# Where a Newton iterate, a fake-quantized weight and a feed-forward tile's logits stand in the instruction order of a two-layer kernel

### Which function is being tuned?

```python
# x [16,128,128] (batch, time, channel), c [16,128]
x = x + attn(values_softmax_weighted(c, x))        # 16 heads of 8, attention over the 16 batch rows of a time step
x = x + ffn(c2(c, x))                              # c2: gelu(c @ Wp + bp) @ W_u + x @ W_e ("logits")
x = x + ssm(rnn(x, h0=c))                          # needs inv(V), V = v_re + i v_im; tanh RNN over 128 steps
x = x + inner_ffn(gru(x, h0=c))                    # GRU over 128 steps

def fake_quant_weight(w):                          # both weights of ffn, 128 x 512 each
    scale = max(abs(w)) / 127
    wq = clip(round(w / scale), -128, 127) * scale
    return w + (wq - w)
# ffn weight = fake_quant_weight(W) + 2 * (A, B low-rank product); exact gelu between the two
```

### What does the change do?

In the attention, `newton_x(n - 1)` on PE goes ahead of the transposes and scores, and its eviction on ACT ahead of the transposes' evictions; `newton_d(n)` on DVE goes from behind the softmax's subtraction to behind its maximum. The weight work on DVE is split by matrix and spread over other chunks. `ident`, `vmask`, `w_o` load on another queue with a semaphore of their own, `c2_w` loads ahead of the second group of x, and the condition's Gelu runs ahead of the first chunk's evictions. Newton's tables 1 to 3 are made on ACT instead of DVE. In the feed-forward, the logits of tile t + 1 are made in tile t, steps of the tile shift forward by one, and in a tick the feed-forward's Gelu stands behind the RNN's tanh; without a GRU step, `rnn_rest` comes early in the step on DVE.

```diff
 # PE, attention chunk
+                if back:
+                    newton_x(n - 1)
                 if back:
                     pe.wait_ge(s_exp, c)
...
                     attn_o(c - 2)
-                newton_x(n - 1)
                 if c == 0:
+                    newton_x(n - 1)
+                    element_logits(1)
                     qkv(1, 1)
...
-                if c == 0:
-                    element_logits(1)
 # PE, before the chunks
+            element_logits(0)
             pe.wait_ge(ld_att, ATT_LOADS)
             qkv(0, 0)
             newton_t(0)
             cond_sum(1)
             newton_x(0)
-            element_logits(0)
             newton_t(1)
+            pe.wait_ge(ld_id, ID_LOADS)
 # PE, feed-forward
-            return bank[(1, 0, 2, 3)[k]] if t == 0 else bank[2 + k % 2]
+            return bank[k] if t == 0 else bank[2 + k % 2]
...
-                if j == 0:
-                    ff_logits(t)
-                if 1 <= j <= FB:
-                    ff_fc(t, j - 1)
-                if j > FB:
-                    ff_proj(t, j - FB - 1)
-                if j == CT - 1:
-                    ff_proj(t, FB - 1)
+                if j < FB:
+                    ff_fc(t, j)
+                else:
+                    ff_proj(t, j - FB)
+                if j == CT - 2 and t + 1 < NT:
+                    ff_logits(t + 1)
...
             for k in range(2, FB):
                 ff_proj(0, k)
+            ff_logits(1)
 # ACT, attention chunk
+                newton_ev(n - 1)
                 if back:
                     act.wait_ge(s_pt, c)
...
-                newton_ev(n - 1)
...
+                if 2 <= c < 1 + len(NEWTON_SCALES):
+                    act.wait_ge(ld_id, ID_LOADS)
+                    act.activation(two_i[:, c - 1, :], ident[:, :], ACT.Copy,
+                                   scale=2 * NEWTON_SCALES[c - 1]).then_inc(n_tab, 1)
 # ACT, before the chunks
             cond_exp(0)
+            element_gelu()
...
             cond_exp(1)
-            element_gelu()
 # ACT, ticks
-                if 2 <= j < 2 + FB:
-                    ff_gelu(t, j - 2)
+                if 1 <= j < 1 + FB:
+                    ff_gelu(t, j - 1)
...
-                    if isinstance(k, int) and k < NT - 1:
-                        ff_step(k + 1, j)
                     if gru:
...
                         act.activation(r_hi[:, :], ps, ACT.Tanh, bias=b_rnn[:, 0:1]).then_inc(r_h16, 1)
+                    if isinstance(k, int) and k < NT - 1:
+                        ff_step(k + 1, j)
 # DVE, attention chunk
                     dve.tensor_reduce(pmax[:, :].rearrange("p (k h) -> p k h", k=2), sc, AX.X, ALU.max).then_inc(s_pmax, 1)
+                if back and front:
+                    newton_d(n)
...
-                if front:
+                if c == 0:
                     newton_d(n)
...
-                if 8 <= c < 13:
-                    weights_quant(c - 8)
-                if c in (NCH - 3, NCH - 2):
-                    weights_eff(c - NCH + 3)
+                if c == 9:
+                    weights_quot(0)
+                    weights_quot(1)
+                    weights_round(0)
+                if c == 10:
+                    weights_round(1)
+                    weights_clip(0)
+                if c == 11:
+                    weights_clip(1)
+                    weights_err(0)
+                if c == NCH - 4:
+                    weights_back(0)
+                if c == NCH - 3:
+                    weights_eff(0)
+                    weights_err(1)
+                if c == NCH - 2:
+                    weights_back(1)
+                if c == NCH - 1:
+                    weights_eff(1)
 # DVE, ticks
-                if j == 0:
-                    ff_in(t)
+                if j == CT - 1 and t + 1 < NT:
+                    ff_in(t + 1)
...
+                    if rnn and not gru:
+                        rnn_rest(k, par, j)
```

More of the change, by code:

```diff
@@ L122, in build @@
         two_i = sb("two_i", [128, len(NEWTON_SCALES), 128])
-        exp_warm = sb("exp_warm", [128, 1])
+        exp_warm = sb("exp_warm", [128, 3])
         fro = sb("fro", [128, 4])
@@ L192, in build @@
         gs_end = sb("gs_end", [128, 2, CH])
-        ld_c, ld_w, ld_u, ld_att, ld_ff, ld_v, ld_rec, ld_l1, ld_b = (
-            sem(n) for n in ("ld_c", "ld_w", "ld_u", "ld_att", "ld_ff", "ld_v", "ld_rec", "ld_l1", "ld_b"))
+        ld_c, ld_id, ld_w, ld_u, ld_att, ld_ff, ld_v, ld_rec, ld_l1, ld_b = (
+            sem(n) for n in ("ld_c", "ld_id", "ld_w", "ld_u", "ld_att", "ld_ff", "ld_v", "ld_rec", "ld_l1", "ld_b"))
         ld_x = [sem("ld_x" + str(g)) for g in range(len(GROUPS))]
@@ L200, in build @@
             sem(n) for n in ("c_prod", "c_sum", "c_max", "c_sub", "c_exp", "c_tot", "c_rec", "c_wts"))
-        (w_abs, w_max, w_row, w_top, w_diag, w_spread, w_scale, w_quot, w_round, w_err, w_lora, w_effs) = (sem(n) for n in (
-            "w_abs", "w_max", "w_row", "w_top", "w_diag", "w_spread", "w_scale", "w_quot", "w_round", "w_err", "w_lora", "w_effs"))
+        (w_abs, w_max, w_row, w_top, w_diag, w_spread, w_scale, w_quot, w_round, w_clip, w_back, w_err, w_lora, w_effs) = (sem(n) for n in (
+            "w_abs", "w_max", "w_row", "w_top", "w_diag", "w_spread", "w_scale", "w_quot", "w_round", "w_clip", "w_back", "w_err", "w_lora", "w_effs"))
         (u_1, u_g, u_2, u_w, n_sq, n_fro, n_neg, n_sum, n_rec, n_x0) = (sem(n) for n in (
@@ L209, in build @@
              "s_res"))
-        (n_t, n_d, n_x, n_ev) = (sem(n) for n in ("n_t", "n_d", "n_x", "n_ev"))
+        (n_t, n_d, n_x, n_ev, n_tab) = (sem(n) for n in ("n_t", "n_d", "n_x", "n_ev", "n_tab"))
         (f_lg, f_lgc, f_fc, f_ge, f_pr, f_x) = (sem(n) for n in ("f_lg", "f_lgc", "f_fc", "f_ge", "f_pr", "f_x"))
@@ L253, in _ @@
             load_x(0)
-            for dst, src in ((w_qkv[:, :, :], "w_qkv"), (kmask[:, :], "kmask"), (w_o[:, :], "w_o"),
-                             (vmask[:, :], "vmask")):
+            for dst, src in ((w_qkv[:, :, :], "w_qkv"), (kmask[:, :], "kmask")):
                 sp.dma_start(dst, d[src]).then_inc(ld_att, 16)
-            load_x(1)
             for dst, src in ((c2_w[:, :, :], "c2_w"), (c2_b[:, :], "c2_b")):
                 sp.dma_start(dst, d[src]).then_inc(ld_u, 16)
+            load_x(1)
             load_x(2)
@@ L300, in _ @@
             sp.wait_ge(stored, 16 * (LAST + 2))
-        W_LOADS, U_LOADS, ATT_LOADS, FF_LOADS, V_LOADS, L1_LOADS = 16 * 1, 16 * 2, 16 * 5, 16 * 3, 16 * 2, 16 * 18
+        W_LOADS, U_LOADS, ATT_LOADS, FF_LOADS, V_LOADS, L1_LOADS = 16 * 1, 16 * 2, 16 * 2, 16 * 3, 16 * 2, 16 * 18
+        ID_LOADS = 16 * 3
         @block.gpsimd
@@ L374, in _ @@
             pool.wait_ge(ld_att, ATT_LOADS)
+            pool.wait_ge(ld_id, ID_LOADS)
             k_heads(0, 0)
@@ L614, in ff_fc @@
                 if t == 0:
-                    if k == 0:
+                    if k == 1:
                         pe.wait_ge(w_effs, 2)
@@ L630, in ff_proj @@
                     pe.wait_ge(s_res, NCH)
+                if t == NT - 1 and k == 0:
+                    pe.wait_ge(v_out, 6)
                 pe.wait_ge(f_ge, FB * t + k + 1)
@@ L879, in _ @@
                 act.dma_start(dst, d[src]).then_inc(ld_v, 16)
-            act.dma_start(ident[:, :], d["ident"]).then_inc(ld_att, 16)
+            for dst, src in ((ident[:, :], "ident"), (vmask[:, :], "vmask"), (w_o[:, :], "w_o")):
+                act.dma_start(dst, d[src]).then_inc(ld_id, 16)
             act.wait_ge(zeros_set, 1)
-            act.activation(exp_warm[:, :], ones[:, 0:1], ACT.Exp)
+            act.activation(exp_warm[:, 0:1], ones[:, 0:1], ACT.Exp)
             def element_gelu():
+                act.activation(exp_warm[:, 1:2], ones[:, 0:1], ACT.Gelu)
                 act.wait_ge(ld_u, U_LOADS)
@@ L888, in element_gelu @@
                 act.activation(u_c2[:, :], bank[0][:, 0:B], ACT.Gelu, bias=c2_b[:, 0:1]).then_inc(u_g, 1)
-                act.activation(exp_warm[:, :], ones[:, 0:1], ACT.Exp)
+                act.activation(exp_warm[:, 2:3], ones[:, 0:1], ACT.Exp)
             def cond_exp(g):
@@ L1133, in weights_scale, with weights_quot, weights_round, weights_clip @@
                 dve.wait_ge(s_div, 4)
[L1135 to L1152, removed]
+            def weights_quot(k):
+                dve.tensor_scalar(wq[:, k, :], w_ff[:, k, :], winv[:, k:k + 1], None, ALU.mult).then_inc(w_quot, 1)
+            def weights_round(k):
+                dve.wait_ge(w_quot, 2)
+                dve.tensor_scalar(wq2[:, k, :], wq[:, k, :], ROUND, ROUND, ALU.add, ALU.subtract).then_inc(w_round, 1)
+            def weights_clip(k):
+                dve.wait_ge(w_round, k + 1)
+                dve.tensor_scalar(wq[:, k, :], wq2[:, k, :], -QMAX - 1, QMAX, ALU.max, ALU.min).then_inc(w_clip, 1)
+            def weights_err(k):
+                dve.wait_ge(w_clip, k + 1)
+                dve.scalar_tensor_tensor(wq2[:, k, :], wq[:, k, :], wscale[:, k:k + 1], w_ff[:, k, :],
```

(26 more changed lines are left out.)

### What does the profiler show before the change?

One profiled execution on the slowest core, in us unless ns is written; L12 is line 12 of the kernel. 1 busy time (PEld: TensorE's weight loads), 2 busy tenths in 40 slices (PEclk: granted clock), 3 DMA queues, 4 the chain that ended last, 5 costly groups with the idle time before them and its releaser, 6 DMA issues.

```text
span 433.9 us, 13197 instructions
## 1 busy us (share of the span) xinstructions
PE 374.5 (86%) x4294; PEld 293.6 (68%) x4294; DVE 316.9 (73%) x1556; ACT 244.1 (56%) x1209; POOL 213.9 (49%) x594
## 2 busy tenths in 40 slices
PE   4779988889898888998999999999999999888752
PEld 3557666664445576887877878878878778666541
DVE  4787887873165487777887887898888888785684
ACT  2644444434565655476666766766766766543463
POOL 3478978992015635436346355364463463542000
PEclk9999999999999955555555555555555555555555
DMA  7611111110000000000000000000000000000000
GB/s 202 134 24 26 26 22 27 28 32 2 0 2 0 3 2 2 2 2 1 2 3 2 2 14 3 2 13 0 0 12 0 0 12 2 2 3 12 2 12 25
DMA packets 25350, 7.16 MB, mean 16 GB/s; under 512 B 19432, under 2 KB 24624, under 8 KB 25296
## 3 DMA queue, kind: packets, MB, share of 16 engines
q1 hardware_dynamic: 23536, 6.15, 6.5%
q10 hardware_dynamic: 1760, 0.34, 0.4%
HBM read 4.38 MB, written 2.10 MB: 15 GB/s over the span
## 4 chain that ended last, share of the span: by engine, by line
PE 55%; DVE 27%; ACT 10%; issue 7%; DMA 1%; ACTq 0%; DVEq 0%
PE psum L718 9%; PE psum L698 7%; PE psum L708 4%; PE psum L689 4%; PE psum L632 3%; DVE rh_hi L1487 3%; ACT g_r L1024 2%; DVE hg_lo L1537 2%; PE psum L621 2%; DVE hg_hi L1533 2%; DVE rh_lo L1491 2%; PE psum L503 2%; PE psum L699 2%; PE psum L726 2%; PE psum L509 2%
## 5 line engine op out<-in xcount | busy, mean ns | idle before, releaser
L408 POOL TENSOR_TENSOR fac_a<-root,inv_a 128x32 f32<-128x32 f32 x32 | 8.1, 254 | 119.7 <-DVE root L1394 90.1
L1024 ACT ACTIVATE g_r<-psum 128x16 f32<-128x16 f32 x128 | 23.6, 185 | 56.0 <-PE psum L699 55.3
L695 PE MATMUL psum<-hg_hi,w_lo 128*128 128x16 f16 x254 | 47.7, 191 | 6.9 <-DVE hg_hi L1533 6.5
L1050 ACT ACTIVATE add<-psum 128x16 f32<-128x16 f32 x128 | 23.8, 186 | 40.8 <-PE psum L699 38.2
L695 PEld LDWEIGHTS psum<-hg_hi,w_lo 128*128 128x128 f16 x254 | 32.8, 129 | 18.8 <-DVE hg_hi L1533 17.2
L698 PE MATMUL psum<-hg_lo,w_lo 128*128 128x16 f16 x254 | 38.3, 184 | 7.8 <-DVE hg_lo L1537 2.5
L1487 DVE TENSOR_TENSOR rh_hi<-g_r,hg 128x16 f16<-128x16 f32 x127 | 23.2, 182 | 29.1 <-ACT g_r L1024 27.6
L344 POOL TENSOR_TENSOR kbd<-kv,kmask 128x512 f32<-128x512 f32 x32 | 33.7, 1074 | 20.2 <-ACT kv L919 12.1
L696 PE MATMUL psum<-hg_hi,w_hi 128*128 128x16 f16 x254 | 43.4, 174 | 0.0
L393 POOL TENSOR_TENSOR m<-a,s_w 128x32 f32<-128x32 f32 x128 | 37.6, 294 | 10.0
L1033 ACT ACTIVATE h_rnn<-psum,b_rnn 128x16 f32<-128x16 f32 x128 | 35.7, 279 | 11.5 <-PE psum L699 11.3
(11 more groups left out here) (228 smaller groups left out, 1361.0 us busy)
## 6 DMA issues: line engine op xcount, KB each, us to landing
v_dram<-kv SPq DMA_DIRECT2D x15, 64.0 KB, 2.4
v_c<-v_dram SPq DMA_DIRECT2D x15, 64.0 KB, 1.8
out_t<-x_all SPq DMA_DIRECT2D x7, 128.0 KB, 1.9
x_all<-in_x SPq DMA_DIRECT2D x3, 256.0 KB, 5.0
w_ff<-in_w_ff SPq DMA_DIRECT2D x1, 512.0 KB, 7.0
w_rec<-in_w_rec SPq DMA_DIRECT2D x1, 256.0 KB, 6.2
w_qkv<-in_w_qkv SPq DMA_DIRECT2D x1, 192.0 KB, 2.8
x_all<-in_x SPq DMA_DIRECT2D x1, 192.0 KB, 3.7
```

Of the source, the lines that this page charges most:

```text
L695: pe.matmul(ps, w_lo[:, w, :], hi, start=False, stop=False, skip_group_check=True)
```

### How fast was the old version?

| what | value |
|---|---|
| median of 3 runs | 439.15 us (436.9 to 443.71) |
| the profiled execution: its time, its span | 435.69 us, 433.9 us |
| PE busy | 374.5 us, 86% of the span |
| DVE, ACT, POOL busy | 316.9, 244.1, 213.9 us |

### What was expected?

In the attention PE with the Newton chain woven into it sets the pace, POOL next. Terms 4.5 + 1.5 + 1.4 + 1.5 = about 9 us, from 439.15 to 430.5 us; range 424 to 438.5.

### What happened to the run time?

New time over old: 0.9886, so faster.

| what | before | after |
|---|---|---|
| median of 7 runs each | 437.25 us (436.03 to 443.71) | 432.91 us (431.55 to 433.86) |
| ratio after to before, 95% interval | | 0.9886 (0.9851 to 0.9921) |
| span of the profiled execution | 433.9 us | 430.1 us |

What follows compares the result with a forecast made beforehand.

Steps and rivals of the forecast that it cites:

- the split weight work is off the path: Attention, DVE: the weight work split by matrix and spread over other chunks was taken to delay nothing; no time counted.
- Newton's iterate ahead of the transposes: Attention, PE: most of the 6.1 us wait for the iterate's eviction goes, part comes back; attention 4.5 us less.
- The risk that the forecast named: Seven attention chunks: DVE waits at Newton's difference, subtraction behind it; with an earlier clock fall the gain goes, 441 us.
- POOL as the next limit: Attention: POOL, busy 18.63 of 20 us, allows about 4.4 us a chunk, against about 4.7 to 5.5 us now.
- Prologue: Ahead of the second eviction: the Gelu's table switch leaves; 1.5 us counted of two loads, DVE's softmax chain then limits.
- Logits and tanh: Ticks 0 to 2: the logits' wait of 1.4 us goes, and perhaps 1.5 of the 6.6 us for the tanh.
- The clock: Fall between 150 and 160 us: at the same moment, somewhat more gain, not summed; if brought forward, part is lost.

### Why the forecast had the direction right and twice the gain

The forecast was 430.5 us in a range of 424 to 438.5, from 439.15. Measured were 432.91 us, from 437.25 in the larger set of runs. Direction and range held; the gain was 4.3 us instead of 8.65 (the forecast's terms add up to 8.9). That the time came within 2.4 us of 430.5 is in part luck: 1.9 us of it is that the kernel before measured lower in the larger set. Point by point:

- **The main cause of the gain that came.** The end of the attention comes 2.3 us earlier (98.6 to 96.3 us for its last exponential), and the stretch from there to the first GRU step is 1.7 us shorter (51.0 to 49.3). The second part is the feed-forward's order: with it put back alone the stretch was 51.0 us again and the kernel took 434.35 us. The first part is only in part what the forecast had in mind. With the old Newton order put back alone the attention, from its first exponential to its last, took 80.8 us, 0.9 us more than with the change. Making Newton's tables on DVE again, in the run that put all of DVE's moved work back (433.10 us), cost 2.1 us up to the ninth exponential; the forecast gave this part of the change no price.
- **The main cause of the gain that did not come.** The forecast said that the split weight work is off the path. That step failed, and it hid the rest. In the changed kernel the quantization on DVE stands ahead of the attention's output, for which PE waits (1.86 us in chunk 9). With the quantization left out the kernel took 427.84 us, 5.1 us less, of which 4.1 us are in the attention's trace; in the old Newton order leaving it out was worth 1.9 us (432.83 to 430.94). Of the 4.1 us the change itself brought 1.4: with the weight work in its old places, and whole, the attention took 33.4 us from its ninth exponential to its last, and 34.8 us as changed. The new Newton order and the new tables with the weight work left as it was were not run; from these numbers an estimate for them is 1.4 us less than the changed kernel.
- **Newton's iterate ahead of the transposes, 4.5 us for the attention.** The mechanism was right: the wait for the iterate fell from 7.6 to 3.2 us. Its worth was not: with the old Newton order put back alone the kernel took 432.83 us, no different from 432.91, and the attention 0.9 us more. Without the quantization the same reordering was worth 3.1 us (430.94 to 427.84). So the wait went, and 2 us of what it was worth were taken up by the next queue, DVE's. The risk that the forecast named, Newton's difference ahead of the softmax's subtraction, is there too: in the second chunk that subtraction began at 22.28 us, and at 21.26 with the old order and no quantization, with the first exponential at 16.5 us in both. Even without the quantization the order brought 3 us and not 4.5; what takes the rest was not tested.
- **POOL as the next limit.** It was busy 18.63 of 20 us in the kernel before, and the forecast took it for the limit behind the Newton chain. Without the quantization a chunk lasted 4.7 us, close to the 4.4 us worked out for POOL's four pieces, with POOL busy 18.32 and PE 19.32 of 20 us; with it the same three chunks lasted 5.1 to 6.8 us. The floor was in about the right place, whether PE or POOL makes it was not told apart, and DVE's queue stood above both. The forecast read the chunks of the kernel before as 4.7 to 5.5 us long; between the exponentials up to the thirteenth they were 5.2 to 7.2 us.
- **Prologue, 1.5 us.** The first exponential of the attention did not move (16.4 to 16.5 us). The two table loads left the stretch, but the second group of x now landed later and its product on DVE began at 7.92 instead of 6.88 us. With the prologue put back, but for the queue on which three loads moved, the kernel took 434.22 us with an interval that overlaps the changed kernel's; this term stays open between 0 and 1.3 us.
- **Logits and tanh, 1.4 and 1.5 us.** Together 1.7 us were measured. In the trace the wait of PE's feed-forward product for the logits fell from 1.2 us to 0.2, and the wait of the RNN's weight load for the tanh from 6.6 to 4.7 us, less than a third. These two fell by 2.9 us, as forecast, but 0.9 us of waiting for the tanh came up at another weight load of PE, and 1.7 us was what the kernel got. Which of the two orders gave what was not run apart.
- **The clock.** The forecast left open whether its fall stays in place. Between 150 and 155 us the mean granted clock was 0.74 before, which puts the fall from 2.4 to 1.2 GHz at 152.4 us; between 145 and 150 us it was 0.75 after, at 147.5 us. That is 2.8 and 1.9 us behind the first GRU step, so the fall moved forward by 4.9 us where the work moved by 4.0, 0.9 us more. Neither the gain nor the loss that the forecast left open is seen: GRU steps began at 149.6, 151.8, 153.9, 156.0 us in the kernel before, 2.1 to 2.2 us apart on either side of the fall.

The moved weight work ran into contention. The two quotients of 128x512 took 0.93 us before, in chunk 8 with POOL in a cast and then idle, and 2.34 us after, in chunk 9 beside a POOL product of two SBUF operands. The Trainium skill, "SBUF — State Buffer", section "Who interferes with whom", says that DVE and GpSimd share one pair of ports as an exclusive lock, and lists `tensor_scalar` among the operations that can take it; this case's trace agrees, with 0.93 against 2.34 us. It was not always DVE that lost: beside the same POOL product the rounding of both matrices took 0.68 us in the kernel with the weight work put back, and POOL's two took 2.62 us instead of 2.1. The Trainium skill, "PSUM — Partial Sum Buffer", section "Engine vs sequencer instructions", calls the queues of ScalarE, VectorE and GpSimd strict FIFO. By that rule an output that is ready waits behind whatever the program put ahead of it, and the trace agrees: PE's product of probabilities and values began at 66.70 us and took 0.65 us, the attention's output on DVE began at 69.78 us, directly behind the quotients and the rounding; without them it began at 67.46.

### What carries over to other kernels?

Before pricing a wait that a reorder removes, list for the same chunk every other result that the busy engine waits for, with what stands ahead of it in its own engine's queue; the second of them caps the gain. Work that "nobody waits for" is on the path when it stands ahead of something that is waited for, and the cheapest test is to leave it out once in each order: 0 against 3.1 us here. A move of such work is to be priced too: it can land beside an engine that slows it, and halves can cost more than the whole (1.02 and 1.06 us against 0.68 for the rounding). Cut points of the span priced what whole-kernel times could not: the stretch from the last exponential to the first GRU step was 49.2 to 49.4 us in six kernels, while the times of one kernel scattered by 1 to 4 us.

### What did the runs show of the hardware?

- The same DVE operation on the same shape took 0.94 us or 2.34 us for two of them, by what POOL ran beside it. A subtraction of 128x16 took 1.06 us in the changed kernel, where it began at 9.33 us, 0.02 us behind a POOL product, and 0.17 us without the quantization, where it began at 9.00 us and the product at 9.96.
- In the execution with the prologue put back the granted clock was 0.73, 0.50 and 0.92 in the three stretches of 2 us from 90 to 96 us, behind 6 us, from 84 to 90, in which PE was busy throughout, and 0.9 us in which it was busy for 0.28; the 32 products of a chunk's scores took 1.15 instead of 0.71 us there, and the two chunks around it lasted 9.8 us instead of 8.5. No other of the eight executions profiled here had such a dip, though the changed kernel's PE was busy in the same way at that place (6.00 us of 6 from 83.5 to 89.5 us, then 0.38 us of 1).
- The clock rose later in the execution with the feed-forward put back: a Newton product of two passes took 0.80 us at 14.53 us, where the changed kernel's took 0.49 at 13.79, although the windows show 1.00 for both. The trace's own record of the full clock begins at 17.1 us there and at 10.9 us in the changed kernel. This execution's second exponential came at 24.1 instead of 22.7 us.
- In the changed kernel a switch of activation tables cost 1.28 us and nothing visible besides: the load began at 5.34 us, 0.02 us behind the exponential before it, and the next activation at 6.64.
